# Self-attention on one core: slots and banks for the transposed probabilities, exponentials three heads ahead, the last weighing of a tile inside the next tile, two band stores moved

## The edit

Transposed probabilities get six places, taken in turn over all heads (`pt_slot`), and three banks in turn (`t_bank`) in place of the order 4, 5, 7, 5. A copy waits for the `weigh` that frees its own place (`pt_free`). Exponentials run three heads ahead of the copies instead of four. `weigh` of a group stands behind the third transpose of the next group instead of the second, and the last group of a tile is weighed inside the next tile; bank 6 is then emptied by ACT after the fourth head of that tile. The bands of tiles 2 and 3 are stored by SP in the attention (in tiles 0 and 1, at the second group) instead of just before the loop's next pass. To make room, `am` gives way to `qrc`, and `zeros` shrinks to 128 columns and is read repeatedly.

```diff
-ARENA = 26976
+ARENA = 27500
+PTS = 6
-TBANKS = (4, 5, 7, 5)
+TBANKS = (4, 5, 7)
+WEIGH_AT = 2
+EMPTY_AT = 3
...
-        PTs = carve(HG * 512, (HG, 512))
+        PTs = carve(PTS * 512, (PTS, 512))
...
+        def pt_slot(t, h):
+            return (t * H + h) % PTS
+        def t_bank(t, h):
+            return TBANKS[(t * H + h) % len(TBANKS)]
+        def copies(u):
+            made = list(range(u + 1))
+            by_dve = sum(1 for i in made if i % HG == DVE_EVAC)
+            return len(made) - by_dve, by_dve
+        def pt_free(t, h):
+            u = t * H + h - PTS
+            return u // HG + 1 if u >= 0 else 0
...
+        EXPS_AHEAD = HG - 1
...
                         store_probs(t, g)
                         if g:
                             load_band(t, g - 1)
+                        if g == 1 and t < 2:
+                            store_band(sp, b, t + 2)
                     load_band(t, NG - 1)
...
                 store_out(3)
-                store_band(sp, b + 1, 2)
-                store_band(sp, b + 1, 3)
...
                 def evac(t, h):
                     m, j = (b * T + t) * NG + h // HG, h % HG
                     act.wait_ge(transposed, m * HG + j + 2)
-                    act.wait_ge(pv_done, m + 1)
-                    act.activation(PTs[:, j, :], bank(TBANKS[j]), ACT.Copy).then_inc(pt_copied[0], 1)
+                    act.wait_ge(pv_done, T * NG * b + pt_free(t, h) + 1)
+                    act.activation(PTs[:, pt_slot(t, h), :], bank(t_bank(t, h)), ACT.Copy).then_inc(pt_copied[0], 1)
                 def attn_act(t, last):
                     for h in range(H):
-                        if h + AHEAD < H:
-                            exps(t, h + AHEAD)
+                        if h + EXPS_AHEAD < H:
+                            exps(t, h + EXPS_AHEAD)
                         elif not last:
-                            exps(t + 1, h + AHEAD - H)
+                            exps(t + 1, h + EXPS_AHEAD - H)
                         if t == 0 and h == HG - 1:
                             act.wait_ge(out_stored, 16 * T * b + 1)
                         if h % HG != DVE_EVAC:
                             evac(t, h)
+                        if t and h == EMPTY_AT:
+                            empty(t - 1, False)
+                    if last:
+                        empty(t, True)
+                def empty(t, last):
                     act.wait_ge(pv_done, (b * T + t + 1) * NG + 1)
...
                 def transpose_probs(t, h):
                     tile = b * T + t
                     g, j = divmod(h, HG)
                     pe.wait_ge(probs_ready, tile * H + h + 2)
-                    if j == 3:
-                        pe.wait_ge(pt_copied[1], m + 2)
-                    else:
-                        pe.wait_ge(pt_copied[0], 3 * m + (0, 2, 1)[j] - 2 + 3)
+                    by_act, by_dve = copies(t * H + h - len(TBANKS))
+                    pe.wait_ge(pt_copied[0], b * ACT_COPIES + by_act + 3)
+                    pe.wait_ge(pt_copied[1], b * T * NG + by_dve + 1)
...
                             transpose_probs(t, h)
-                            if g and j == 1:
+                            if j == WEIGH_AT and g:
                                 weigh(t, g - 1)
-                    weigh(t, NG - 1)
+                            elif j == WEIGH_AT and t:
+                                weigh(t - 1, NG - 1)
+                    if last:
+                        weigh(t, NG - 1)
```

More of the change, by code:

```diff
@@ L57 @@
 UNDER = 2.0 ** -24 - 1.0
-ARENA = 26976
+ARENA = 27500
+PTS = 6
 HC = H // 2
 TAB0 = HC * NREL + 5 * 4 * VD + EV + 2 * E
-START_MEMSETS = 2
+START_MEMSETS = 3
 PARTS = 3
-TBANKS = (4, 5, 7, 5)
+TBANKS = (4, 5, 7)
+WEIGH_AT = 2
+EMPTY_AT = 3
 DVE_EVAC = 1
@@ L121, in build @@
         wgT, wuT, wdT = sb("wgT", [128, 2, FF]), sb("wuT", [128, 2, FF]), sb("wdT", [128, NFF, E])
-        zeros = sb("zeros", [128, 512], bf16)
+        zeros = sb("zeros", [128, 128], bf16)
         xin = sb("xin", [128, T, E])
@@ L130, in build @@
         ss, rn = sb("ss", [128, 2, 16]), sb("rn", [128, 2, 16])
-        am, qsc, qrc = (sb(n, [128, 2, FF // QB]) for n in ("am", "qsc", "qrc"))
+        qsc, qrc = (sb(n, [128, 2, FF // QB]) for n in ("qsc", "qrc"))
         nmax = sb("nmax", [128, HG])
@@ L397, in close @@
                 assert self.n == OWN[self.name], (self.name, self.n)
+        zero_row = zeros[:].unsqueeze(1).broadcast_to([128, 4, 128])
+        def pt_slot(t, h):
[9 more added lines that the diff above has]
+            return u // HG + 1 if u >= 0 else 0
         def bcast(v, n):
@@ L430, in quant_scale @@
             eng.wait_ge(quant_out, k + 2)
-            st(eng.tensor_reduce(am[0:parts, p, 0:nb], X.rearrange("p (b c) -> p b c", c=QB), AX.X, ALU.max,
+            st(eng.tensor_reduce(qrc[0:parts, p, 0:nb], X.rearrange("p (b c) -> p b c", c=QB), AX.X, ALU.max,
                                  apply_absolute_value=True))
             eng.wait_ge(st.sem, st.all())
-            st(eng.tensor_scalar(qsc[0:parts, p, 0:nb], am[0:parts, p, 0:nb], 1.0 / 6.0, 1e-12, ALU.mult, ALU.max))
+            st(eng.tensor_scalar(qsc[0:parts, p, 0:nb], qrc[0:parts, p, 0:nb], 1.0 / 6.0, 1e-12, ALU.mult, ALU.max))
             eng.wait_ge(st.sem, st.all())
@@ L479, in wsrc @@
             return (raw_wg if kind == "g" else raw_wu)[0:GR, 2 * i:2 * i + 2, :].rearrange("p a b -> p (a b)")
+        ACT_COPIES = T * NG * (HG - 1)
         AHEAD = HG
+        EXPS_AHEAD = HG - 1
         def store_band(eng, nb, t):
@@ L536, in _ @@
                 sp.dma_start(bias_scr[t].rearrange("h (p r) -> p h r", r=SKEW),
-                             zeros[:, 0:2 * SKEW].bitcast(f32).unsqueeze(1).broadcast_to([128, H, SKEW])).then_inc(zeros_stored, 16)
+                             prod.rearrange("p j c -> p (j c)")[:, 0:SKEW].unsqueeze(1).broadcast_to([128, H, SKEW])).then_inc(zeros_stored, 16)
             def load_ctx(nb):
@@ L710, in _ @@
                 sp.wait_ge(q_loaded[g], 16 * (T * NB + 1) + 1)
-            for t in range(T):
+            for t in range(2):
                 sp.wait_ge(bias_stored[t], 16 * (NB + 1) + 1)
@@ L718, in _ @@
             pool.memset(zeros[:], 0.0).then_inc(setup_pool, 1)
+            pool.memset(prod[:, 0:2, :], 0.0).then_inc(setup_pool, 1)
             def slot(nb, s):
@@ L1084, in attn_act @@
                     act.activation(OT[:, t, :], bank(6), ACT.Copy).then_inc(o_evac, 1)
-                for h in range(AHEAD):
+                for h in range(EXPS_AHEAD):
                     exps(0, h)
@@ L1330, in evac @@
                     dve.wait_ge(transposed, m * HG + j + 2)
-                    dve.wait_ge(pv_done, m + 1)
-                    dve.tensor_copy(PTs[:, j, :], bank(TBANKS[j])).then_inc(pt_copied[1], 1)
+                    dve.wait_ge(pv_done, T * NG * b + pt_free(t, h) + 1)
+                    dve.tensor_copy(PTs[:, pt_slot(t, h), :], bank(t_bank(t, h))).then_inc(pt_copied[1], 1)
                 def edge_sum(t, g):
@@ L1571, in slot @@
                         for k in (4, 5):
-                            mm(bank(k), zeros[:, 0:128], zeros[:], True, True, skip_group_check=True)
+                            mm(bank(k), zeros[:], zero_row, True, True, skip_group_check=True)
                     pe.wait_ge(cs_ready, cstep(nb, s))
@@ L1713, in transpose_probs @@
                     g, j = divmod(h, HG)
-                    m = tile * NG + g
                     pe.wait_ge(probs_ready, tile * H + h + 2)
-                    if j == 3:
-                        pe.wait_ge(pt_copied[1], m + 2)
-                    else:
-                        pe.wait_ge(pt_copied[0], 3 * m + (0, 2, 1)[j] - 2 + 3)
+                    by_act, by_dve = copies(t * H + h - len(TBANKS))
+                    pe.wait_ge(pt_copied[0], b * ACT_COPIES + by_act + 3)
+                    pe.wait_ge(pt_copied[1], b * T * NG + by_dve + 1)
                     for k in range(T):
-                        i = tr(bank(TBANKS[j], k * 128, (k + 1) * 128),
+                        i = tr(bank(t_bank(t, h), k * 128, (k + 1) * 128),
                                P[:, g % 2 * HG + j, PAD + k * 128:PAD + (k + 1) * 128])
@@ L1739, in weigh @@
                             i = mm(PS[32 * j:32 * j + VD, 6 * 512 + g * 128:6 * 512 + (g + 1) * 128],
-                                   Vcur[:, k, h, :], PTs[:, j, k * 128:(k + 1) * 128],
+                                   Vcur[:, k, h, :], PTs[:, pt_slot(t, h), k * 128:(k + 1) * 128],
                                    g == 0 and k == 0, True, skip_group_check=True)
@@ L1752, in attn_pe @@
                             transpose_probs(t, h)
-                            if g and j == 1:
+                            if j == WEIGH_AT and g:
                                 weigh(t, g - 1)
-                    weigh(t, NG - 1)
-                mm(bank(6), zeros[:, 0:128], zeros[:], True, True, skip_group_check=True)
+                            elif j == WEIGH_AT and t:
```

(4 more changed lines are left out.)

## The program it belongs to

```python
attn1 = jnp.einsum('bhqd,bhkd->bhqk', q, k)
attn2 = jnp.einsum('bhqd,qkd->bhqk', q, rk2)      # rk2 = rel_k[clip(j - i, -20, 20) + 20]
attn = jax.nn.softmax((attn1 + attn2) / scale, axis=-1)
w1 = jnp.einsum('bhqk,bhkd->bhqd', attn, v)
w2 = jnp.einsum('bhqk,qkd->bhqd', attn, rv2)      # the same with rel_v
x = (w1 + w2).transpose(0, 2, 1, 3).reshape(B, S, E)
```

## Baseline

| | |
|---|---|
| median of 3 runs | 3245.91 us (3245.44 to 3255.4) |
| profiled execution, its own time | 3251.1 us |
| its span in the trace | 3249.3 us |
| PE busy | 2704.0 us (83%) |
| DVE busy | 1776.8 us (55%) |
| ACT busy | 1240.5 us (38%) |
| POOL (GpSimd) busy | 1293.0 us (40%) |
| DMA | 271.38 MB, mean 84 GB/s |

### Its profile

How to read it: one execution, slowest core, us unless ns; L and a number is a source line. 1 busy time by engine, 2 the same in 40 slices (tenths; PEclk the granted TensorE clock), 3 DMA queues, 4 the chain that set the end, 5 groups by cost and what they waited for, 6 DMA issues and landing times.

```text
span 3249.3 us, 51172 instructions
## 1 busy us (share of the span) xinstructions
PE 2704.0 (83%) x15346; PEld 1865.8 (57%) x15346; DVE 1776.8 (55%) x4053; ACT 1240.5 (38%) x2184; POOL 1293.0 (40%) x1037
## 2 busy tenths in 40 slices
PE   3687899679987899778996789868997789967997
PEld 1365566455665557555665556555665556645565
DVE  5646545556455554566455563655445654555635
ACT  1237223443336323362235433363234622354232
POOL 2443344425443244433534253532444245342534
PEclk8799899989998899998999899988999989988999
DMA  8617002840058200860038300671018600483007
GB/s 239 118 37 181 22 1 70 176 124 1 7 125 181 57 1 17 172 170 12 1 81 183 106 1 7 139 186 38 1 34 176 160 1 7 94 181 89 1 7 138
DMA packets 491264, 271.38 MB, mean 84 GB/s; under 512 B 222747, under 2 KB 486772, under 8 KB 487668
## 3 DMA queue, kind: packets, MB, share of 16 engines
q1 hardware_dynamic: 449636, 260.78, 33.4%
q10 hardware_dynamic: 41280, 6.55, 1.9%
HBM read 136.11 MB, written 131.16 MB: 82 GB/s over the span
## 4 chain that ended last, share of the span: by engine, by line
PE 62%; issue 9%; DVE 7%; ACT 6%; DMA 2%; SPq 2%; POOL 1%; ACTq 1%; DVEq 0%; POOLq 0%
PE PS L1543 55%; PE PS L1546 7%; ACT arena L1066 2%; ACT arena L1059 2%; DMA prob_scr<-arena 1%; DVE arena L457 1%; SPq L486 1%; DVE PS L1325 1%; DVE arena L1253 1%; POOL rstd L407 1%; DVE nmax L1325 0%; DMA arena<-bias_scr 0%; DMA q_scr<-arena 0%; DVE arena L1242 0%; SPq L554 0%
## 5 line engine op out<-in xcount | busy, mean ns | idle before, releaser
L1543 PE MATMUL PS<-arena 128*17 128x128 f32 (+6 forms) x6864 | 810.4, 321 | 73.1 <-ACT arena L1066 60.2
L1546 PE MATMUL PS<-ident,arena 128*128 128x128 f32 x3362 | 551.8, 293 | 280.7 <-ACT arena L1066 129.2
L1543 PEld LDWEIGHTS PS<-arena 128*17 128x17 f32 (+3 forms) x6864 | 550.0, 128 | 253.9 <-issue 105.5
L1546 PEld LDWEIGHTS PS<-ident,arena 128*128 128x128 f32 x3362 | 415.7, 151 | 480.3 <-ACT arena L1066 162.1
L1543 PE MATMUL PS<-cwk,arena 128*128 128x512 f32 (+1 forms) x936 | 477.3, 635 | 2.7 <-ACT arena L952 2.7
L407 POOL TENSOR_TENSOR crn<-crn,mhalf 128x8 f32<-128x8 f32 (+1 forms) x234 | 417.6, 1791 | 126.6 <-DVE crn L1234 124.9
L1325 DVE CUSTOM_DVE_ANT_0 PS<-PS,arena 128x512 f32<-128x512 f32 x512 | 344.3, 710 | 169.3 <-PE PS L1543 98.1
L1059 ACT ACTIVATE arena<-PS,nmax 128x512 f32<-128x512 f32 x512 | 351.0, 690 | 138.7 <-DVE nmax L1325 82.5
L947 ACT ACTIVATE arena<-PS 128x512 f32<-128x512 f32 (+1 forms) x234 | 139.6, 597 | 686.7 <-PE PS L1543 686.7
L844 POOL TENSOR_TENSOR arena<-arena,mass_mask 128x512 f32<-128x512 f32 x128 | 163.5, 1277 | 467.4 <-ACT arena L1059 447.9
L1066 ACT ACTIVATE arena<-PS 128x512 f32<-128x512 f32 x384 | 229.0, 597 | 114.6 <-PE PS L1543 111.3
(11 more groups left out here) (160 smaller groups left out, 3729.7 us busy)
## 6 DMA issues: line engine op xcount, KB each, us to landing
arena<-bias_scr SPq DMA_DIRECT2D x130, 336.0 KB, 3.2
prob_scr<-arena SPq DMA_DIRECT2D x128, 336.0 KB, 4.1
bias_scr<-arena SPq DMA_DIRECT2D x132, 256.0 KB, 4.2
q_scr<-arena SPq DMA_DIRECT2D x144, 128.0 KB
arena<-q_scr SPq DMA_DIRECT2D x132, 128.0 KB, 3.4
arena<-k_scr SPq DMA_DIRECT2D x18, 768.0 KB, 11.9
arena<-prob_scr SPq DMA_DIRECT2D x128, 80.0 KB, 3.7
arena<-far_scr SPq DMA_DIRECT2D x18, 546.0 KB, 7.2
```

What stands on the lines that cost most here:

```text
L1543: return pe.matmul(o, l, r, start=start, stop=stop, **kw)
L1546: return pe.transpose(o, i, ident[0:i.shape[0], 0:i.shape[0]])
```

## Timing with the edit

The edit saved 3.8% of the run time.

The changed kernel takes 3122.91 us (median of 4 runs, 3121.29 to 3129.45) beside 3250.65 us of the kernel before: ratio 0.9615, 95% interval 0.9598 to 0.9631, 127.7 us less. The profiled execution takes 3123.3 us, its span is 3121.5 us.

What follows compares the result with a forecast made beforehand. No engine was taken as full; three engines and DMA lie close together. Tiles give 10 us a sequence, with the start together 12, eight times 96: 3245.9 - 96, about 3150 us, range 3095 to 3205 in 8 cases of 10.

Steps and rivals of the forecast that it cites:

- The ring of copy, transposes, weighing and copy: Attention groups: four places make ACT idle 1.2 us of 5.42; six places open this, third tile 4 us less.
- The third tile: Third tile of the attention: from 23.0 us to 19 us, 4 less, above the floor of its engines and DMA.
- The first two tiles: First two attention tiles: DMA already takes 19.9 of 25.5 us and a band store is added; 2 us less each.
- The start: Attention's start: without the two band stores ahead of it the window comes earlier, 2 to 5 us a sequence.
- The attention's sum: Whole attention: 10 us from the tiles, with the start together 12 us a sequence, eight times 96 us.
- the last: Short last tile of the attention: some 2 us less a sequence.

## Review

### Why the prediction was right, and where its reasons were not

The forecast was 3150 us with a range of 3095 to 3205; 3122.91 us was measured (ratio 0.9615, 0.9598 to 0.9631). It was 96 us for 128. The main cause is that ACT, and PE behind it, wait less in the attention. Over the eight sequences the attention went from 826.0 to 731.1 us; in it ACT stood idle 281.5 us before and 207.5 after, PE 248.9 and 149.2. ACT's copies waited 111.3 us for the weighing before and 5.7 after, and its wait at the tiles' ends, 36.4 us, is gone; against that its wait for the store of the probabilities grew from 52.7 to 145.3 us.

No single part carries the gain. Put on one after the other, each kernel measured beside the kernel before, the parts took the ratio from 1 to 0.9877 (the two band stores moved away from the loop's end), to 0.9777 (exponentials three heads ahead in place of four), to 0.9724 (last group of a tile weighed inside the next), and to 0.9618 (places, banks in turn, weighing behind the third transpose). Of the kernel before's 3298 us these are 41, 33, 17 and 35 us. Taken out of the finished kernel one at a time, they cost 19, 27, 14 and 35 us, 95 in all and not 126: the parts overlap, and what one is worth depends on which others are there. The intervals are some 0.3 to 0.4% each, about 10 us, so the time of the tile ends (17 or 14 us) is not clear of noise.

- **The ring of copy, transposes, weighing and copy, which the six places were to open, 4 us in a late tile.** The wait was real: 1.2 us of every 5.4 us group, ended by the weighing. But the places alone were not what removed it. With four places and the earlier weighing put back alone the kernel stayed at 0.9636; with the old order of banks put back as well it went to 0.9724. Whether the banks in turn would have done without the six places no run shows. And removing the wait could not return 1.2 us a group in full, since the store that frees half of P became the next wait at once. With four places put back, ACT waited 102.8 us for the weighing again but only 99.8 us for the store, where the changed kernel, on another chip of that series, waited 179.1. The third tile gained 3.0 us a sequence (188.9 to 164.6 over eight), not 4.

- **The lead of the exponentials stood at nothing in the sum, without a reason.** It is worth 0.8 to 1.0%, shown from both ends: taken back alone in the changed kernel (0.9701 against 0.9618), and put on alone on top of the moved stores (0.9777 against 0.9877). With four heads ahead ACT, before it copied head h, had to do the exponential of head h+4, whose scores PE writes immediately ahead of the transposes of head h, and whose maximum DVE must then find. The timeline before shows it as a small wait of 0.2 to 0.3 us on DVE's maximum, once a group, as in the row below (0.23 us, third tile of the fifth sequence). With the lead put on top of the moved stores these waits fell from 118 to 14 in number, and the median group of the last tile from 5.48 to 5.08 us, although the weighing held ACT as long as before.

```profile
1802.08 0.69 ACT L1059 ACTIVATE arena<-PS,nmax 128x512 f32<-128x512 f32 x1 [0.23 <-DVE nmax L1325]
```

- **The first two tiles, forecast to gain 2 us each, as DMA is near its limit there.** The reason was right, the size was not. The second tile became slower, 191.5 to 203.8 us over eight sequences, while the DMA share there went from 0.74 to 0.86 (fifth sequence). Three runs bear out that DMA sets the pace in these tiles. With the band stores put back in front, the start lost 69 us over the eight sequences and the remainder of the first two tiles won them back, for an attention of 773.2 us against 775.5. With three quarters of the store of the probabilities left out, the attention fell by 60 us. And the changed kernel itself, on another chip, took 44 us longer in the attention, 42 of them up to the end of the second tile, and waited 179.1 us for the store instead of 145.3.

- **The start, forecast to win 2 to 5 us a sequence when the band stores leave it.** It won more, but not by the stores alone. From the first bias to the ninth exponential, the first that needs the late window, 128.0 us went to 76.1, 6.5 us a sequence; the gap at SP's branch back to the loop's start, which the forecast had not counted, was a part of it (7.9 us before, 3.6 after, ahead of the fifth sequence). From the first bias to the second group's first copy 133.0 us went to 60.0, 9 us a sequence. That is mostly the lead: with four heads ahead this copy stands behind the ninth exponential, with three it does not. With the lead put back alone the stretch took 106.7 us, with the stores put back alone 67.2, in the changed kernel of the same series 62.3. And what the stores give at the start is borrowed, as the point above shows: beside the other parts they are worth 0.58% (0.9676 to 0.9618), and their traces put that outside the attention.

- **The term that was missing: 33 us outside the attention.** After the last attention the kernel took 283.9 us and then 273.2: the last pass of the loop had stored two bands for a sequence that does not exist, and the kernel's end waited for them. Before the loop, where ACT now stores two bands instead of four, 8.4 us went. Between attentions 13.8 us went. With the two stores put back, 4.2 us came back before the loop, 8.1 after the last attention and 6.1 between. The 13.8 us go with the granted clock. In both kernels the seven stretches between attentions took 269.1 to 270.2 us where the clock's mean was 0.962 of full speed, and 272.5 to 275.1 us where it was 0.938 to 0.944. Before, one stretch of the seven was of the first kind and four of the second; after, four and one. What set the clock was not tested. In the attention the clock's mean rose as well, from 0.91 to 0.93. If TensorE had been the limit there throughout, that would be 27 of the 95 us, an estimate from the clock's records and an upper bound; whether it is cause or consequence of the shorter waits no run separates. (The means mix stretches at 2.4 GHz, full speed, with shorter ones at 1.2.)

The attention's sum, 12 us a sequence forecast and 11.9 measured, came out by errors that cancel, which is luck: the start and the first tile gave 8.9 us for 4, the second tile lost 1.5 us where it was to gain 2, the third gave 3.0 for 4 and the last 1.5 for 2, and the lead was left out.

### What to carry to other kernels

When a wait can come from more than one link, here a place and a bank, undo the links together before crediting any of them, and look for what stands behind it. Here four places alone cost 0.2% and four places with the old banks 1.1%, and behind the ring stood the DMA, so that the gain was not the sum of the waits that went. Count the heads by which one engine runs ahead through the other engine's own order: one step less lead took a round trip over two engines out of ACT's path. Work prefetched for the next pass of a loop is also done in the last pass, and there nothing follows that could hide it.

### What the runs showed of the hardware

SP's branch back to the loop's start took 6.6 to 9.1 us in seven passes of the kernel before, with the two band stores just issued, and 3.0 to 4.3 us without them; with them put back into the changed kernel 9.8 to 11.7 us, against 4.0 to 5.2 us without. At the loop's end, where the branch falls through, it takes 0.1 us. Transfers of the instruction queues (16384 and 8192 bytes) lie in these gaps; that they are what SP waits for no run isolates. The Trainium skill, "Runtime: NRT & Kernel Launch", section "Instruction fetch mechanics", says that a taken branch whose target is not held on the engine forces a DMA fetch of it before execution goes on. The traces are in line with that, and they add that the gap is 4 to 6 us longer right behind the two stores.
